# Four graph layers on one chip: the last attention's activation with its sign turned, long weights in pieces, new lists of order

## The chip, the cores and the metric

The kernel runs on the eight cores of one Trainium2 chip. Each core has a matrix engine (TensorE, PE in the profile, with its weight loads as PEld), VectorE (DVE), ScalarE (ACT), GpSimd (POOL) and SyncE (SP), which here only issues transfers. The engines work through lists of their own and meet by semaphores. The metric is the device time of the slowest core in microseconds, median of several runs.

## What is computed

The input is 64 graphs of 128 nodes with 256 features and one adjacency matrix. Four layers follow one another, each added to its input and normalised over the features:

```python
x = _layernorm(x + _L0_gnn_ref(...))   # one-head graph attention, leaky slope 0.2
x = _layernorm(x + _L1_gnn_ref(...))   # 8-head attention with q, k, v, out projections
x = _layernorm(x + _L2_gnn_ref(...))   # 4-head graph attention, elu, one-head graph attention, elu, FFN, layernorm
x = _layernorm(x + _L3_gnn_ref(...))   # degree * (x Wi + b) + adj (x Wj)
```

The place of the change is the third layer's second attention:

```python
    h = jax.nn.elu(_gat_heads(enc_inputs, adj, W_heads, a_heads))
    out = _gat_heads(h, adj, W_out[None], a_out[None])[:, 0]
    out = jax.nn.elu(out)
    ffn = jnp.maximum(out @ w1 + b1, 0.0) @ w2 + b2
    y = ffn + out
```

With a as the attention's result, elu(a) is max(a, min(exp(a), 1) - 1).

## The kernel before

Each core has 8 graphs, in four pairs (0 to 3). A pair owns two of the eight banks of PSUM (the tensor `ps`) and a fixed part of one arena in SBUF. Every product in full precision is made of three matrix products of a high and a low half (lines 272 to 274, helper `three`); the high half is written by ScalarE from PSUM (helper `high`, L529), the low half by VectorE (helper `low`, L855) or by GpSimd (L420, L475, L485). So each stage of a pair goes TensorE, ScalarE, VectorE or GpSimd, TensorE.

A stage has the same name on all engines: `wh_0`, `wh_1` (first projection), `g0a` to `g0c`, `pt0`, `av0` (first attention), `n0` (normalisation, VectorE's statistics and GpSimd's root), `x1T` (transpose), `q`, `k`, `v`, `s0` to `s3` (scores), `e`, `p`, `o` (softmax, transposed probabilities, values), `oT`, `wo`, `n1`, `x2T`, `er`, `g2a` to `g2d`, `gx` (third layer's first attention), `hT0` to `hT3` (its heads, with Relu, Exp and a maximum), `wh3_0`, `wh3_1` (48 products for each pair), `g3a` to `g3c`, `pt3`, `av3` (its second attention), `o3T`, `f1`, `f2` (FFN), `n2`, `n3`, `x3T`, `mm0`, `mm1`, `am`, `n4` (last layer), then the store. `stage.pair` is written as in wh3_1.3.

What each engine does in which order is written out by hand in the table `ORDER` (line 54): one list of stage.pair for each engine. There is no scheduler at run time. An engine that waits for something holds up all that stands behind it in its list, so what stands ahead of a late stage matters.

The places that the change and the prediction touch:

- `weight_high` (ScalarE, L523) writes the high half of a weight when its transfer has landed; `weight_low` (GpSimd, L400) the low half, one instruction for each weight. Wh and Wout have 2048 columns, W3 1024, the others 512. The semaphore W_lo counts these. TensorE waits for it in `ready`, and SyncE in `stack`.
- `stack` (SyncE, L350) issues twelve transfers inside SBUF for each pair, which lay q and k out for the scores, once q and k are written, v is done and some of the weights are split. s0 of the pair waits for them.
- `x0` is the split of a pair's input: ScalarE L570, then GpSimd L420. wh_0 of the pair waits for it.
- `product` (VectorE, L759) multiplies a weight with an attention vector; 16 such for Wh (stages Pa0 to Pa3) and 16 for Wout (Po0 to Po3), of 256 columns, all operands in SBUF.
- `av3`: ScalarE takes Exp of the two graphs' attention from PSUM into `ob`; VectorE takes the minimum with 1 and subtracts 1 in place (L1030), then the maximum with the scaled attention (L1033). `o3T` transposes `ob`, GpSimd adds b2 to it.
- `normed` (ScalarE, L561) applies a normalisation; `store` (SyncE, L355) sends a pair out when its second graph is done.

Of the kernel before, what the change touches and what calls it, by code (L numbers as in the profile page):

```python
# [47 lines left out]
SPLIT = {"W0": "W0", "Wq": "Wqkvo", "Wk": "Wqkvo", "Wv": "Wqkvo", "Wo": "Wqkvo", "Wh": "Wh", "Wout": "Wout", "w1": "W3", "w2": "W3", "W3": "W3"}  # L48

# [13 lines left out]
        W0.0 x0.0 x0.1 wh_0.0 wh_1.0 Wq.0 wh_0.1 g0b.0 Wk.0 wh_1.1 g0c.0 x0.2 pt0.0 Wv.0 g0b.1 Wo.0 g0c.1 wh_0.2 pt0.1 wh_1.2
        n0b.0 x1T.0 g0b.2 x0.3 Wh.0 q.0 g0c.2 k.0 n0b.1 wh_0.3 pt0.2 wh_1.3 v.0 x1T.1 g0b.3 q.1 g0c.3 Wout.0 pt0.3 v.1 k.1
        n0b.2 w1.0 x1T.2 e0.0 p0.0 e1.0 o0.0 w2.0 q.2 k.2 p1.0 e2.0 W3.0 v.2 o1.0 n0b.3 p2.0 x1T.3 e0.1 p0.1 e3.0 o2.0 e1.1
        o0.1 q.3 k.3 p3.0 e2.1 p1.1 v.3 o3.0 e0.2 o1.1 oT.0 e1.2 p0.2 e3.1 p2.1 p1.2 o0.2 p3.1 o2.1 n1b.0 o1.2 x2.0 e0.3 o3.1
        e2.2 x2T.0 oT.1 p0.3 p2.2 e3.2 er.0 e1.3 o0.3 o2.2 p3.2 p1.3 n1b.1 g2b0.0 x2.1 g2b1.0 x2T.1 o3.2 g2c0.0 o1.3 g2c1.0
        er.1 e2.3 oT.2 g2b0.1 g2d0.0 p2.3 g2d1.0 g2c0.1 e3.3 o2.3 gx0.0 p3.3 g2b1.1 n1b.2 gx1.0 g2c1.1 o3.3 x2T.2 g2d0.1 hT0.0
        hT1.0 g2d1.1 oT.3 hh0.0 er.2 gx0.1 hT2.0 hh1.0 x2.2 gx1.1 g2b0.2 hh2.0 hT3.0 hT0.1 hh3.0 g2b1.2 n1b.3 hh0.1 hT1.1 x2T.3
        g2c0.2 hT2.1 hh1.1 wh3_0.0 g2c1.2 er.3 hT3.1 hh2.1 wh3_1.0 hh3.1 g2b0.3 g3b.0 g2d0.2 g2c0.3 g2b1.3 g2d1.2 g3c.0 g2c1.3  # L70
        wh3_0.1 x2.3 wh3_1.1 pt3.0 g2d0.3 gx0.2 g2d1.3 gx1.2 g3b.1 av3.0 g3c.1 gx0.3 hT0.2 o3T.0 pt3.1 hT1.2 hh0.2 gx1.3 av3.1
        f1.0 f1h.0 hT2.2 hT0.3 hh1.2 hh0.3 o3T.1 hT3.2 hh2.2 hT1.3 hh3.2 hh1.3 f1.1 hT2.3 hT3.3 f1h.1 wh3_0.2 hh2.3 hh3.3
        wh3_1.2 g3b.2 n3b.0 g3c.2 wh3_0.3 pt3.2 wh3_1.3 x3T.0 g3b.3 av3.2 g3c.3 pt3.3 mm0.0 o3T.2 n3b.1 av3.3 f1.2 f1h.2 o3T.3
        mm1.0 x3T.1 f1.3 f1h.3 mm0.1 n3b.2 mm1.1 x3T.2 mm0.2 mm1.2 n3b.3 x3T.3 mm0.3 mm1.3 n4b.0 n4b.1 n4b.2 n4b.3""",
    "DVE": """
# [1346 lines left out]
```

## Time and profile before

| | us |
|---|---|
| median of 3 runs | 237.44 (236.64 to 238.05) |
| profiled execution | 236.29 |
| its span, slowest core | 234.5 (230.3 to 234.5 over the cores) |
| TensorE busy | 196.0, 84% |
| ScalarE busy | 172.6, 74% |
| VectorE busy | 168.1, 72% |
| GpSimd busy | 118.7, 51% |

The profile shows one execution on its slowest core. A line of a timeline is start, duration, engine, line of the kernel, operation, output and inputs by name, and in brackets the idle time ahead of it with what ended it. Ends of matrix products are modelled, so a run of them is best read by their starts.

### The profile page before, as it was taken

To read this page: it belongs to the slowest core of one execution; us is meant where nothing else is said; L and a number is where in the kernel's file an instruction comes from. 1 tells how busy PE (TensorE), PEld (TensorE's weight loads), DVE (VectorE), ACT (ScalarE), POOL (GpSimd) and SP (SyncE) were. 2 spreads that over 40 slices of the span, in tenths; PEclk is the share of its full clock that TensorE was granted. 3 is DMA by queue.
4 is the path that set the end of the run, shared out by engine and by line. 5 is a ranking of instruction groups with operands and counts; after the bars stand their busy time and mean duration, and the time that the engine had idled before them with its cause. 6 is when DMAs were issued, how large, how long until landed. Compare 5 with 4: busy or idle time off the path is not lost.

```text
span 234.5 us, 4229 instructions; the slowest of 8 cores (230.3 to 234.5 us)
## 1 busy us (share of the span) xinstructions
PE 196.0 (84%) x1383; PEld 179.5 (77%) x1392; DVE 168.1 (72%) x475; ACT 172.6 (74%) x505; POOL 118.7 (51%) x170
## 2 busy tenths in 40 slices
PE   0277887688799998999989999999999997877750
...
DMA packets 8486, 16.53 MB, mean 70 GB/s; under 512 B 1296, under 2 KB 3600, under 8 KB 7952
## 3 DMA queue, kind: packets, MB, share of 16 engines
...
## 4 chain that ended last, share of the span: by engine, by line
PE 60%; ACT 16%; DVE 9%; DMA 5%; SPq 4%; issue 3%; POOL 2%; ACTq 0%; POOLq 0%; DVEq 0%
PE ps L272 15%; PE ps L274 14%; PE ps L273 14%; ACT sm L612 4%; DMA xn<-in_x_n 4%; SPq L350 3%; PE ps L1122 3%; PE ps L1208 2%; ACT m L553 2%; PE ps L1234 2%; ACT pT_hi L529 2%; PE ps L1235 2%; PE ps L1219 2%; PE ps L1145 1%; DVE scrap L759 1%
## 5 line engine op out<-in xcount | busy, mean ns | idle before, releaser
L475 POOL TENSOR_TENSOR hT_lo<-he,hT_hi 128x512 fp32r<-128x512 f32 x16 | 20.7, 1306 | 11.8 <-ACT hT_hi L682 11.8
L612 ACT ACTIVATE sm<-ps,s1neg 128x128 f32<-128x128 f32 x64 | 23.0, 397 | 0.4 <-DVE s1neg L927 0.4
L272 PE MATMUL ps<-hT_lo,w_hi 128*128 128x256 f32 x64 | 18.4, 287 | 0.6 <-DVE hT_lo L855 0.6
L272 PE MATMUL ps<-w_lo,hT_hi 128*128 128x258 f32 x64 | 18.4, 288 | 0.0
L407 POOL TENSOR_TENSOR n_ve<-n_mv,eps_t 128x2 f32<-128x2 f32 x20 | 4.6, 230 | 27.3 <-DVE n_mv L874 27.3
L274 PE MATMUL ps<-w_hi,hT_hi 128*128 128x258 f32 x64 | 18.1, 283 | 0.0
L273 PE MATMUL ps<-w_hi,hT_lo 128*128 128x258 f32 x64 | 18.1, 282 | 0.0
L274 PE MATMUL ps<-hT_hi,w_hi 128*128 128x256 f32 x64 | 17.9, 280 | 0.0
L273 PE MATMUL ps<-hT_hi,w_lo 128*128 128x256 f32 x64 | 17.8, 279 | 0.0
L272 PE MATMUL ps<-w_lo,xT_hi 128*128 128x258 f32 x16 | 6.7, 421 | 11.9 <-POOL xT_lo L420 11.9
L449 POOL TENSOR_TENSOR onat<-onat,s1rec 128x128 f32<-128x128 f32 x16 | 6.5, 403 | 19.2 <-DVE s1rec L936 9.9
L1234 PE MATMUL ps<-vals,pT_lo 128*128 128x128 f32 x64 | 15.9, 286 | 0.2
L468 POOL TENSOR_TENSOR m<-m,top 128x512 f32<-128x512 f32 x8 | 8.3, 1042 | 15.3 <-DVE top L989 15.3
L1235 PE MATMUL ps<-vals,pT_hi 128*128 128x128 f32 x64 | 16.0, 286 | 0.0
L1009 DVE SCALAR_TENSOR_TENSOR he<-he,ps 128x512 f32<-128x512 f32 x16 | 10.9, 683 | 6.9 <-ACT he L529 6.9
L612 ACT ACTIVATION_READ_ACCUMULATOR sm<-ps,s1neg 128x1 f32 x64 | 15.2, 237 | 0.0
L529 ACT ACTIVATE pT_hi<-ps 128x512 fp32r<-128x512 f32 x16 | 9.7, 626 | 6.3 <-PE ps L1219 5.1
L1208 PE MATMUL ps<-stacks 96*128 96x128 f32 x64 | 13.0, 331 | 1.4 <-DMA stacks<-kq 1.4
L272 PEld LDWEIGHTS ps<-w_lo,xT_hi 128*128 128x128 f32 x16 | 4.7, 291 | 12.2 <-POOL xT_lo L420 12.2
L1234 PEld LDWEIGHTS ps<-vals,pT_lo 128*128 128x128 f32 x64 | 13.1, 204 | 0.9 <-issue 0.6
L1235 PEld LDWEIGHTS ps<-vals,pT_hi 128*128 128x128 f32 x64 | 13.0, 204 | 0.0
L272 PEld LDWEIGHTS ps<-hT_lo,w_hi 128*128 128x128 f32 x64 | 12.1, 188 | 0.8 <-issue 0.8
...
## 6 DMA issues: line engine op xcount, KB each, us to landing
...
xt<-in_x_t SPq DMA_DIRECT2D x4, 256.0 KB, 7.0
xn<-in_x_n SPq DMA_DIRECT2D x4, 256.0 KB, 10.0
...
```

The source lines that it names most:

```text
L272: nc.tensor.matmul(dst, a[0], b[1], start=start, stop=False)
L273: nc.tensor.matmul(dst, a[1], b[0], start=False, stop=False)
L274: return nc.tensor.matmul(dst, a[0], b[0], start=False, stop=stop)
L350: sp.dma_start(f(g.stacks[DH * j:DH * (j + 1), r:r + QS + 1:QS]), f(g.kq[DH * r:DH * (r + 1), which])) \
L468: nc.gpsimd.tensor_tensor(g.m2[:, b], g.m2[:, b], g.top2[:, 3, b].unsqueeze(2).to_broadcast([P, H2, P]), ALU.mult).then_inc(S["g2_pn"], 1)
L475: nc.gpsimd.tensor_tensor(g.hT[1][:, h], g.he[:, h % 2].rearrange("p (c n) -> p c n", c=C), f(g.hT[0][:, h]), ALU.subtract).then_inc(S["h_ ...
L529: ins = nc.scalar.activation(dst, src, func, **kw)
L612: last = nc.scalar.activation(g.sm[:, r], g.bank(u % 2, slice(r * P, (r + 1) * P)), ACT.Exp, bias=g.s1neg[:, u % 2, r:r + 1], accum_out=g. ...
L1009: V.scalar_tensor_tensor(g.he[:, h % 2], g.he[:, h % 2], -1.0, g.bank(h % 2), ALU.add, ALU.max).then_inc(S["h_f"], 1)
L1208: last = T_.matmul(g.bank(u % 2, slice(r * P, (r + 1) * P)), g.qs[:, r, t, node(b)], g.ks[:, r, t, node(b)], start=False, stop=r == R - 1)
L1234: T_.matmul(to, lo, values, start=True, stop=False)
L1235: last = T_.matmul(to, hi, values, start=False, stop=True)
```

## The change

Three edits.

1. In `av3` ScalarE makes relu(1 - exp(a)) after the Exp, one more pass in place over 512 columns. VectorE no longer has the minimum with 1; it takes the minimum of -a and that, which is -elu(a). For this it makes the negative reciprocal of the softmax sum in `g3c`. The sign is turned back where `ob` is read: ScalarE's `oT_` by scale -1, VectorE's by a fused operation, GpSimd's by a subtraction from b2.
2. GpSimd's low halves of Wh and Wout are made in four pieces each, of W3 in two. The counts of W_lo that are waited for follow. The store of a pair is issued graph by graph, each when its own half is normalised.
3. The lists of all engines but SyncE are new.

```diff
-        w1.0 o0.0 w2.0 W3.0 o1.0 o2.0 xr.3 o0.1 o3.0 o1.1 n1.0 ...
+        W0.0 x0.0 x0.1 g0s.0 Wq.0 g0s.1 x0.2 Wk.0 n0.0 g0s.2 xr.0 x0.3 Wv.0 n0.1 Wo.0 Wh.0 Wh.1 g0s.3 xr.1 Wh.2 n0.2 xr.2 Wh.3
...
+PIECES = {n: 1 if n not in ("Wh", "Wout", "W3") else 2 if n == "W3" else 4 for n in SPLIT}
+LOW = {n: sum(PIECES[m] for m in list(SPLIT)[:k + 1]) for k, n in enumerate(SPLIT)}
...
-                sp.wait_ge(S["W_lo"], list(SPLIT).index(("Wo", "Wh", "W3", "Wout")[g.i]) + 1)
+                sp.wait_ge(S["W_lo"], LOW[("Wo", "Wh", "W3", "Wout")[g.i]])
...
             def store(g):
-                sp.wait_ge(S["x4"], g.all)
-                sp.dma_start(out_v[g.i], g.xo[:]).then_inc(S["out"], 16)
+                for b in range(G):
+                    sp.wait_ge(S["x4"], g(b + 1, G))
+                    sp.dma_start(out_v[g.i][:, b], g.xo[:, b]).then_inc(S["out"], 16)
...
                     hi, lo, src = main(name)
+                    if PIECES[name] > 1:
+                        size = hi.shape[1] // PIECES[name]
+                        hi, lo, src = (t[:, g.i * size:(g.i + 1) * size] for t in (hi, lo, src))
                     nc.gpsimd.tensor_tensor(lo, src, f(hi), ALU.subtract).then_inc(S["W_lo"], 1)
...
-                nc.gpsimd.tensor_tensor(g.ob[:], g.ob[:], row["b2"], ALU.add).then_inc(S["ob"], 1)
+                nc.gpsimd.tensor_tensor(g.ob[:], row["b2"], g.ob[:], ALU.subtract).then_inc(S["ob"], 1)
...
                          scale=g.top3[:, 3, b:b + 1])
+                high("o3_e1", g.all, g.ob[:], g.ob[:], "o3_e", ACT.Relu, scale=-1.0, bias=1.0)
...
-                high("oT_hi", g.all, g.cT[0][:].rearrange("p c n -> p (c n)"), g.bank(1), "oT_ps")
+                high("oT_hi", g.all, g.cT[0][:].rearrange("p c n -> p (c n)"), g.bank(1), "oT_ps", scale=-1.0)
...
                 V.reciprocal(g.top3[:, 3], g.top3[:, 2]).then_inc(S["g3_r"], 1)
+                dve.wait_ge(S["g3_r"], g(1, 2))
+                V.tensor_scalar(g.top3[:, 2], g.top3[:, 3], -1.0, None, ALU.mult).then_inc(S["g3_r"], 1)
...
-                V.tensor_scalar(g.ob[:], g.ob[:], 1.0, -1.0, ALU.min, ALU.add).then_inc(S["o3_e1"], 1)
                 dve.wait_ge(S["o3_e1"], g.all)
                 for b in range(G):
-                    last = V.scalar_tensor_tensor(g.ob[:, b], g.bank(0, slice(b * D, (b + 1) * D)), g.top3[:, 3, b:b + 1], g.ob[:, b], ALU.mult,
-                                                  ALU.max)
+                    last = V.scalar_tensor_tensor(g.ob[:, b], g.bank(0, slice(b * D, (b + 1) * D)), g.top3[:, 2, b:b + 1], g.ob[:, b], ALU.mult,
+                                                  ALU.min)
```

How the lists differ is shown at three places. A row is the line of the kernel, the operation, and its output and inputs; the number at a name's end is the pair.

First, ScalarE at the start, from the first normalisation of pair 0 (xn_0) to its k (the second kq_0). `w_hi<-raw_Wh_1` is the high half of Wh, `xT_hi_3<-xt_3` the stage x0.3. Before:

```order
L561 ACTIVATE xn_0<-xn_0,n_off,n_rs 128x256 x2
L529 ACTIVATE x1T_hi_0<-ps 128x512
L529 ACTIVATE xt_2<-ps,top0 128x128 x2
L570 ACTIVATE xT_hi_3<-xt_3 128x512
L523 ACTIVATE w_hi<-raw_Wh_1 128x2048
L529 ACTIVATE kq_0<-ps,colsb 128x256 x2
L553 ACTIVATE xt_2,top0<-xt_2,top0 128x128 x2
L529 ACTIVATE kq_0<-ps,colsb 128x256 x2
```

and now:

```order
L568 ACTIVATE xn_0<-xn_0,n_off,n_rs 128x256 x2
L536 ACTIVATE xt_2<-ps,top0 128x128 x2
L536 ACTIVATE x1T_hi_0<-ps 128x512
L530 ACTIVATE w_hi<-raw_Wh_1 128x2048
L578 ACTIVATE xT_hi_3<-xt_3 128x512
L536 ACTIVATE kq_0<-ps,colsb 128x256 x2
L536 ACTIVATE wh_hi_3<-ps 128x258
L560 ACTIVATE xt_2,top0<-xt_2,top0 128x128 x2
L536 ACTIVATE kq_0<-ps,colsb 128x256 x2
```

The high half of Wh moved ahead of x0.3, and wh_0.3 (wh_hi_3) ahead of the attention of pair 2 and of k.0. TensorE's list changed likewise from `q.0 k.0 wh_0.3 wh_1.3 pt0.2 v.0` to `q.0 wh_0.3 k.0 pt0.2 v.0 wh_1.3`.

Second, VectorE at the same time, from the end of n0.0 to x1T.0 (x1T_lo_0). The rows of top0 and p0_lo_1 are g0c.1 and pt0.1, xn_1 is av0.1 and what follows it n0.1. Before:

```order
L874 BN_AGGR n_mv<-n_bn 128x2 x2
L887 RECIPROCAL top0<-top0 128x2
L889 TENSOR_SCALAR top0<-top0,valid 128x2
L855 TENSOR_TENSOR p0_lo_1<-ps,p0_hi_1 128x256
L855 TENSOR_TENSOR wh_lo_2<-ps,wh_hi_2 128x258 x2
L898 SCALAR_TENSOR_TENSOR xn_1<-ps,top0,xn_1 128x256 x2
L869 BN_STATS n_bn<-xn_1 128x6 x2
L872 MEMSET tick 128x1
L874 BN_AGGR n_mv<-n_bn 128x2 x2
L855 TENSOR_TENSOR x1T_lo_0<-ps,x1T_hi_0 128x512
```

and now:

```order
L883 BN_AGGR n_mv<-n_bn 128x2 x2
L864 TENSOR_TENSOR wh_lo_2<-ps,wh_hi_2 128x258 x2
L896 RECIPROCAL top0<-top0 128x2
L898 TENSOR_SCALAR top0<-top0,valid 128x2
L864 TENSOR_TENSOR p0_lo_1<-ps,p0_hi_1 128x256
L864 TENSOR_TENSOR x1T_lo_0<-ps,x1T_hi_0 128x512
L907 SCALAR_TENSOR_TENSOR xn_1<-ps,top0,xn_1 128x256 x2
```

The low halves of wh of pair 2 moved ahead of g0c.1 and pt0.1, and av0.1 with n0.1 behind x1T.0. Pa0.0 with its four products now stands between av0.1 and n0.1.

Third, ScalarE near the end, from wh3_0.3 on. x3d_3 with 128x128 are g3b.3 and g3c.3, ob_2 is av3.2, hid_hi_3 with 128x256 pt3.3, x3d_1 with 128x256 and hid_hi_1 are f1.1 and f1h.1. Before:

```order
L529 ACTIVATE wh3_hi_3<-ps 128x258
L529 ACTIVATE hid_hi_2<-ps 128x256
L529 ACTIVATE wh3_hi_3<-ps 128x258
L529 ACTIVATE cT_hi_0<-ps 128x512
L529 ACTIVATE x3d_3<-ps,top3 128x128 x2
L529 ACTIVATE ob_2<-ps,top3 128x256 x2
L553 ACTIVATE x3d_3,top3<-x3d_3,top3 128x128 x2
L529 ACTIVATE hid_hi_3<-ps 128x256
L529 ACTIVATE hid_hi_0<-ps 128x256
```

and now:

```order
L536 ACTIVATE wh3_hi_3<-ps 128x258
L536 ACTIVATE hid_hi_2<-ps 128x256
L536 ACTIVATE x3d_1<-ps,colsb 128x256 x2
L536 ACTIVATE x3d_3<-ps,top3 128x128 x2
L725 ACTIVATE hid_hi_1<-x3d_1 128x512
L536 ACTIVATE ob_2<-ps,top3 128x256 x2
L536 ACTIVATE ob_2<-ob_2 128x512
L560 ACTIVATE x3d_3,top3<-x3d_3,top3 128x128 x2
L536 ACTIVATE cT_hi_0<-ps 128x512
L536 ACTIVATE hid_hi_3<-ps 128x256
L536 ACTIVATE cT_hi_2<-ps 128x512
L536 ACTIVATE ob_3<-ps,top3 128x256 x2
```

f1.1 and f1h.1 moved in between wh3_1.3 and g3c.3, av3.2 has its second pass there, and mm0.0 (the last row before) moved behind. TensorE's list changed in the same way: before `f1.1 hT3.3 wh3_0.2 wh3_1.2 f2.1 g3a.2 wh3_0.3 pt3.2 wh3_1.3 x3T.0 av3.2 g3a.3 mm0.0 pt3.3`, now `hT3.3 wh3_0.2 wh3_1.2 o3T.1 wh3_0.3 g3a.2 wh3_1.3 pt3.2 f1.1 g3a.3 av3.2 x3T.0 f2.1 pt3.3`.

## Rows read from the trace of the kernel before

**Rows 1.** The page: busy time, share and instructions; slices in tenths; the chain by engine.

```profile
PE 196.0 (84%) x1383; PEld 179.5 (77%) x1392; DVE 168.1 (72%) x475; ACT 172.6 (74%) x505; POOL 118.7 (51%) x170
...
PE   0277887688799998999989999999999997877750
...
PE 60%; ACT 16%; DVE 9%; DMA 5%; SPq 4%; issue 3%; POOL 2%; ACTq 0%; POOLq 0%; DVEq 0%
```

**Rows 2.** Stretches: PE, PEld, DVE, ACT, POOL busy (instructions), clock, DMA share, GB/s.

```profile
30.00:60.00 30.00, 24.28 (x189) 22.57 (x191) 28.32 (x100) 25.23 (x71) 22.32 (x22) 1.00 0.52 126
60.00:71.00 11.00, 10.60 (x52) 9.96 (x52) 9.36 (x33) 6.16 (x28) 1.20 (x2) 0.53 0.64 144
...
88.00:119.00 31.00, 28.81 (x214) 25.86 (x216) 24.09 (x60) 30.55 (x121) 13.36 (x23) 1.00 0.01 2
...
150.00:180.00 30.00, 30.00 (x233) 28.59 (x232) 20.90 (x42) 27.64 (x66) 16.32 (x16) 1.00 0.01 1
...
193.00:213.00 20.00, 16.27 (x103) 13.29 (x103) 14.38 (x40) 11.13 (x28) 10.63 (x15) 1.00 0.01 2
```

**Rows 3.** ScalarE timeline, 28 to 33 us: start, duration, line, operation; idle before.

```profile
28.69 0.60 ACT L529 ACTIVATE x1T_hi<-ps 128x512 fp32r<-128x512 f32 x1 [0.75 <-PE ps L1122]
...
29.68 0.64 ACT L570 ACTIVATE xT_hi<-xt 128x512 fp32r<-128x512 f32 x1
30.20 1.93 ACT L523 ACTIVATE w_hi<-raw_Wh 128x2048 fp32r<-128x2048 f32 x1
32.01 0.84 ACT L529 ACTIVATE kq<-ps,colsb 128x256 fp32r<-128x256 f32 x2
```

**Rows 4.** VectorE timeline, 25 to 30 us.

```profile
25.68 0.42 DVE L855 TENSOR_TENSOR p_lo<-ps,p_hi 128x256 fp32r<-128x256 f32 x1
...
26.85 0.43 DVE L855 TENSOR_TENSOR wh_lo<-ps,wh_hi 128x258 fp32r<-128x258 f32 x1 [0.42 <-ACT wh_hi L529]
27.31 0.88 DVE L898 SCALAR_TENSOR_TENSOR xn<-ps,top,xn 128x256 f32<-128x256 f32 x2
...
29.32 0.69 DVE L855 TENSOR_TENSOR x1T_lo<-ps,x1T_hi 128x512 fp32r<-128x512 f32 x1
```

**Rows 5.** Timelines of the stacks' issues on SyncE and of their first user.

```profile
36.40 7.81 SPq L350 DMA_DIRECT2D stacks<-kq  x12
...
46.20 0.75 PE L1208 MATMUL ps<-stacks 96*128 96x128 f32 x4 [1.43 <-DMA stacks<-kq]
```

**Rows 6.** Line 759 by form (ns min/median/max), then GpSimd's timeline.

```profile
L759 DVE CUSTOM_DVE_ANT_0 scrap<-raw_Wh,att_h x16: 414/418/1517, 30.3 to 44.3; 128x256 f32<-128x256 f32 x16
...
L759 DVE CUSTOM_DVE_ANT_0 scrap<-raw_Wout,att_out x16: 394/420/2601, 52.4 to 69.4; 128x256 f32<-128x256 f32 x16
...
30.40 1.43 POOL L420 TENSOR_TENSOR xT_lo<-xt,xT_hi 128x512 fp32r<-128x512 f32 x1 [0.43 <-ACT xT_hi L570]
...
36.83 4.58 POOL L400 TENSOR_TENSOR w_lo<-raw_Wh,w_hi 128x2048 fp32r<-128x2048 f32 x1
...
58.44 2.36 POOL L400 TENSOR_TENSOR w_lo<-raw_W,w_hi 128x1024 fp32r<-128x1024 f32 x1 [1.29 <-ACT w_hi L523]
```

**Rows 7.** Lines by form: count, busy us, mean ns, idle before.

```profile
L529 ACT ACTIVATE he<-he 128x512 f32<-128x512 f32 x16 | 10.1, 633 | 0.5
...
L1030 DVE TENSOR_SCALAR ob<-ob 128x512 f32<-128x512 f32 x4 | 1.7, 427 | 1.4 <-ACT ob L529 1.4
```

**Rows 8.** TensorE timeline at three places, and the page's row of the stores.

```profile
117.99 0.35 PE L272 MATMUL ps<-hT_lo,w_hi 128*128 128x256 f32 x1 [0.59 <-DVE hT_lo L855]
...
191.90 0.28 PE L272 MATMUL ps<-w_lo,hT_hi 128*128 128x258 f32 x1
...
196.36 0.44 PE L1324 MATMUL ps<-ident,x3d 128*128 128x128 f32 x2 [0.45 <-ACT x3d L553]
...
206.12 0.28 PE L272 MATMUL ps<-cT_lo,w_hi 128*128 128x256 f32 x1
...
out_x<-xo SPq DMA_DIRECT2D x4, 256.0 KB, 2.2
```

More of the change, by code:

```diff
@@ L61 @@
-        g3s.2 n3.0 n2.1 n3.1 g3s.3 x3T.0 o3T.2 f1h.2 x3T.1 o3T.3 n2.2 f1h.3 n3.2 x3T.2 n2.3 n3.3 n4.0 x3T.3 n4.1 n4.2 n4.3""",
-    "ACT": """
[L63 to L74, printed above, removed]
```

86 lines of the change are left out of this document (51 added, 35 removed).

## The prediction

> **What bounds the kernel now.** I read the page first, then the table of stretches, then the timelines of the engines around the places that the new lists touch. The page gives TensorE 84% of the span and no other engine over 74%, and it is TensorE that holds 60% of the chain that ended last [rows 1]. The slices show that this is three different kernels in a row: a start in which TensorE has gaps, a middle in which it has none, and an end in which it falls to seven and five tenths. The stretches say what stands behind each [rows 2]. From 30 to 60 us VectorE is busy 28.3 of 30 and TensorE 24.3: VectorE sets the pace, with the head of each pair's attention queued behind it. From 60 to 71 the granted clock is 0.53 of full, so its lower level for nearly all of it, and TensorE is full although little work is done. From 88 to 119 ScalarE is busy 30.55 of 31. From 150 to 180 TensorE has no gap at all, and ScalarE is at 27.6 of 30. From 193 on nobody is full (TensorE 16.3 of 20): pair 3's chain from its last product of wh3 to its store is pure latency. A change of order is worth something only in the first and the last of these; in the middle it moves work about without removing any.
>
> I write stage names as the lists do, wh3_1.3 being the stage wh3_1 of pair 3. The profiled execution took 236.29 us, its span of 234.5 and 1.8 around it, and lies 1.15 under the median of 237.44. The sum is made against 236.29 and the difference then put on the median.
>
> **The start of the lists, H.** ScalarE's list puts the high half of Wh (1.93 us) ahead of x0.3, which was the other way round. Before, x0.3 began at 29.68 and Wh followed at 30.20 [rows 3]. Now x1T.0 still ends at about 29.7 and Wh runs to 31.6, so x0.3 ends near 32.3 and GpSimd's low part, 1.43 us as at 30.40 [rows 6], near 33.7. At the same time TensorE's list takes wh_0.3 between q.0 and k.0, where k.0 stood. TensorE is through with q.0 at about 31.6, ScalarE's copy of q having begun at 32.01 [rows 3], and so waits some 2 us for x0.3, with k.0, v.0 and all of pair 0's attention queued behind. Stage v.0 then ends near 37.9, and the twelve stack transfers, which started at 36.40 on its heels and whose landing TensorE waited for until 46.20 [rows 5], start near 38.2. That is +1.8 by TensorE's path. VectorE's path gives more. Before, VectorE did g0c.1 and pt0.1 (the p_lo row of 0.42 and two small ones, some 0.7 together) ahead of wh_lo_2, in time that it had, and av0.1 with n0.1 from 27.31 to the x1T row at 29.32, 2.0 us of work, while TensorE and ScalarE prepared x1T.0 [rows 4]. Now wh_lo_2 comes first and VectorE idles for it, and av0.1 and n0.1 stand behind x1T.0. These 2.0 us and the 0.7 of g0c.1 and pt0.1 are added to an engine that idles 1.7 in the next 30 us [rows 2], so up to 2.7, and about 0.3 more since x1T.0 itself is a little late. The second path is nearer to what sets the pace here, so of 1.8 to 3.0 I take H = +2.8. Nothing before 88 us can give it back, since TensorE is full as soon as it has been fed; the clock's fall at 60 us follows on a stretch in which TensorE waited and need not get shorter.
>
> **Pieces of the long weights, C.** GpSimd's low half of Wh is one instruction of 4.58 us, and becomes four of about 1.15 [rows 6]. Of the 32 long products of VectorE at L759 most take 0.42, but one took 1.52 and one 2.60 us, when GpSimd had an instruction under way that began with it (1.43 us from 30.40, 2.36 us from 58.44) [rows 6]. So a collision costs what is left of GpSimd's instruction: 1.1 and 2.2 us here. W3 in two pieces halves the second one, -1.0; if no product meets a piece -2.2, and if several do, it is a loss (below). C = -1.0. The pieces' extra issues are nothing beside GpSimd's idle half. Wh's and Wout's single instructions met no such product before, so their pieces gain nothing there; a piece also lets n0.2 and xr.1 pass, but xr.2, which now stands ahead of Wh's last piece, waits for n0b.2, and the stacks of pair 1 need that piece. I count that inside H.
> The Trainium skill (SBUF — State Buffer, SBUF: two separate sides) says that VectorE and GpSimd share a port pair as an exclusive lock, held for the whole instruction by whoever starts first. That speaks against pieces as much as for them: each new piece is a new start that can hold up one more product. By that rule the four pieces of Wh, if each met a product, would cost up to what the one instruction lasts, 4.58 us by the row, where the one-off collision costs 2.2.
>
> **The changed activation, A.** ScalarE gets one pass over 128x512 for each pair, VectorE loses one and gets a multiply over two columns. The pass in place `he<-he` takes 633 ns; the removed row takes 427 [rows 7]. In pair 3's chain the one replaces the other, +0.2, and the small multiply is done while ScalarE is at work. For pairs 0 and 1 it falls between 150 and 180 us, where ScalarE has only 2.4 us left of 30 [rows 2] and TensorE is full: two passes, 1.27 us, bounded by 0 (they fit in the gaps) and by 1.3 (they don't). The list is also 2.7 us of TensorE's work further ahead there, so ScalarE is asked for more, and I take +0.4. A = +0.6. The signs of oT_ and the subtraction on GpSimd are the same passes as before: 0.
>
> **Middle, M.** TensorE waits 0.59 us at 117.99 for gx1.0's low part before hT0.0 [rows 8]. ScalarE's list has n1b.2 and x2T.2 behind gx1.0 and hT0.0 instead of ahead, so this wait can go; the two then come later, between 119 and 150, where ScalarE has some 2 us. 0 to -0.6; M = -0.4.
>
> **The end, T.** Ahead of the end of wh3_1.3 TensorE's list no longer has f1.1, f2.1 and pt3.2, that is 26 products. From 150 to 180 us TensorE made 233 in 30 us [rows 2], 0.129 each, so wh3_1.3 ends 3.3 us earlier than now, where its last part stood at 191.90 [rows 8]. But the three are then in front of pair 3: f1.1 ahead of g3a.3, and f2.1, which waits for f1h.1 on GpSimd, ahead of pt3.3, which stands at 196.36 in the rows [rows 8]. On ScalarE f1.1, f1h.1 and av3.2, now with its extra pass, stand ahead of g3c.3. Counted from the end of wh3_1.3 that makes pt3.3 start 7.0 us after it, where it was 4.2; av3.3, held on VectorE by n2.1, comes 2.9 later as well. It is f1.3, at 206.12 in the rows [rows 8], that is reached earlier: 15.8 us after, where it was 13.9, so net -1.4. From there VectorE's list has n2b.2 and n3.2 ahead of f2.3 (+0.5), mm0.1 ahead of n2b.3, and am.2 stands between mm0.3 and mm1.3 on TensorE and waits for VectorE (+0.8). Of 3.3 us nothing is left by that count; between 0 and -1.4 I take T = -0.3.
>
> **The store, S.** Each pair goes out as two transfers of 128 KB, the first 0.5 us earlier; the last one leaves when the whole did before. The row has 2.2 us to landing for 256 KB [rows 8]. Between nothing and a quarter of that, S = -0.1. The Trainium skill (DMA: Bandwidth & Descriptors, Anatomy of one DMA) puts about 2.0 us of a transfer down to a part that does not shrink with its size; by that rule S would be no more than -0.2 too.
>
> Sum: 2.8 - 1.0 + 0.6 - 0.4 - 0.3 - 0.1 = +1.6 us, 237.9 beside the profiled 236.29, and **239.0 us** as a median.
>
> **Rivals.**
> First, the end pays. If H is small and what wh3_1.3 gains goes through as far as f1.3 shows it (-1.4) with VectorE's relief of 0.43 us twice in the end, the sum is H +0.8, C -1.0, A +0.4, M -0.6, T -1.9, S -0.2 = -2.5, **234.9**. For it: the end is latency, and 3.3 us of it start earlier. Against: in the new lists everything that was taken out stands in pair 3's way again, and H must go too. It decides at whether pt3.3 follows wh3_1.3 by under 5 us.
> Second, the start is swallowed. TensorE has 5.7 us of gaps between 30 and 60 [rows 2], and if these take up all but 1.0 of H, the sum is -0.2: **237.2**. Against: those gaps are waits for VectorE and the stacks, which are late as well.
> Third, the lock and the clock go wrong together. Pieces of Wout, w1, w2 and W3 stand in one row on GpSimd. If three products of L759 meet one each (0.8 us a time) and C is so +1.4 instead of -1.0, the sum is +4.0: **241.4**. The same comes from 4.8 us more at the lower clock: TensorE does half the work there, 2.4 us. For it: TensorE waits more in the stretch ahead of the fall. It decides in the L759 row's largest value and the stretch's mean clock.
> That ScalarE's Relu would need another table, so that the new pass cost more than it says, I leave out: Relu and Exp already alternate sixteen times in the stages hT, and the Exp after each Relu takes the 633 ns of the row [rows 7].
>
> **How the numbers follow.** Forecast 0.43, the end pays 0.24, swallowed 0.19, lock and clock 0.14. The forecast's own range, with H from 1.8 to 3.0 and A, M, T and S at their ends, is 237.7 to 240.4. A measurement of this kernel can tell about 0.5%, 1.2 us, from no change. The first rival is faster, with a little from beside it: 0.27. The second, and the third of the forecast's range that lies under 238.6, are the same: 0.28. Slower is the rest of the forecast and the third rival: 0.45. The range for 8 in 10 takes in most of the first and the third rival: 235.0 to 241.6.
>
> **What would show it.** H: stacks of pair 0 issued near 38.2 instead of 36.4, and TensorE waiting about 2 us for xT_lo at 32 us. C: the largest L759 row under 1.7 us. A: rows of about 630 ns for Relu in place on ob, ScalarE over 28.5 busy of 30 between 150 and 180. M: no wait ahead of hT0.0. T: TensorE's last wh3 product about 3.3 less H ahead of 191.90, and pt3.3 7 us later. S: the two last stores 0.5 apart and a last landing of 2.0 to 2.2. The prediction is wrong if the stacks of pair 0 start where they did, or if pt3.3 comes soon after wh3_1.3.

## The result and the profile after

The changed kernel takes 240.92 us (median of 4 runs, 240.21 to 242.63), the kernel before 237.41 beside it (236.64 to 238.05). The ratio is 1.016, 95% interval 1.010 to 1.022: slower by about 3.8 us (3.5 between the two medians), where +1.6 was forecast. Times here and below are medians of all runs, and the ratios leave out runs in which the cores of one die were slower than the others. The profiled execution took 240.99 us with a span of 239.0 on core 1. That core is not typical: the spans of the eight cores have a median of 236.4 us, before 232.3.

The page of the changed kernel, busy time and TensorE's slices:

```profile
PE 196.1 (82%) x1392; PEld 181.4 (76%) x1392; DVE 166.9 (70%) x475; ACT 174.7 (73%) x509; POOL 119.2 (50%) x177
...
PE   0357876798899799998899999999999996886860
```

The same work is done in more time [rows 1]. The stretches of core 1 (columns as in [rows 2]):

```profile
30.00:60.00 30.00, 23.44 (x153) 21.58 (x153) 25.71 (x88) 18.93 (x54) 18.88 (x24) 0.83 0.37 93
60.00:71.00 11.00, 10.03 (x81) 9.18 (x79) 10.17 (x29) 9.91 (x35) 9.21 (x10) 1.00 0.44 101
...
150.00:180.00 30.00, 30.00 (x234) 28.71 (x233) 18.23 (x37) 27.75 (x75) 14.05 (x14) 1.00 0.01 1
193.00:213.00 20.00, 16.60 (x123) 14.91 (x121) 13.68 (x41) 14.64 (x38) 11.69 (x18) 1.00 0.01 2
```

TensorE makes 153 products between 30 and 60 us where it made 189; the clock of 0.83 is this core's own. Core 5, at the full clock from 24 to 76 us, is the better witness of the start. Its timelines, first ScalarE (answers to [rows 3]; the last row is k.0's high half), then TensorE:

```profile
26.36 0.60 ACT L536 ACTIVATE x1T_hi<-ps 128x512 fp32r<-128x512 f32 x1
26.84 1.93 ACT L530 ACTIVATE w_hi<-raw_Wh 128x2048 fp32r<-128x2048 f32 x1
28.65 0.64 ACT L578 ACTIVATE xT_hi<-xt 128x512 fp32r<-128x512 f32 x1
...
33.16 0.84 ACT L536 ACTIVATE kq<-ps,colsb 128x256 fp32r<-128x256 f32 x2
```
```profile
30.68 0.39 PE L275 MATMUL ps<-w_lo,xT_hi 128*128 128x258 f32 x1 [1.26 <-POOL xT_lo L427]
```

The order is the one foreseen, and TensorE waits for xT_lo. On VectorE (answers to [rows 4, 6]) av0.1 and n0.1 now stand behind x1T.0, at 27.60 and 30.84, as foreseen. What was not foreseen are the long ones among the products for the attention rows (now at L768), with GpSimd beside them:

```profile
27.00 0.69 DVE L864 TENSOR_TENSOR x1T_lo<-ps,x1T_hi 128x512 fp32r<-128x512 f32 x1 [1.32 <-ACT x1T_hi L536]
27.60 0.87 DVE L907 SCALAR_TENSOR_TENSOR xn<-ps,top,xn 128x256 f32<-128x256 f32 x2
...
30.84 0.74 DVE L878 BATCH_NORM_STATS2 n_bn<-xn 128x6 f32<-128x256 f32 x2
...
33.21 0.42 DVE L768 CUSTOM_DVE_ANT_0 scrap<-raw_Wh,att_h 128x256 f32<-128x256 f32 x1
...
33.56 1.50 DVE L768 CUSTOM_DVE_ANT_0 scrap<-raw_Wh,att_h 128x256 f32<-128x256 f32 x1
...
34.99 1.50 DVE L768 CUSTOM_DVE_ANT_0 scrap<-raw_Wh,att_h 128x256 f32<-128x256 f32 x1
...
36.76 0.86 DVE L923 SCALAR_TENSOR_TENSOR kq<-ps,colsb,kq 128x256 fp32r<-128x256 f32 x2
```
```profile
30.59 1.49 POOL L407 TENSOR_TENSOR w_lo<-raw_Wqkvo,w_hi 128x512 fp32r<-128x512 f32 x1
...
33.30 1.48 POOL L407 TENSOR_TENSOR w_lo<-raw_Wqkvo,w_hi 128x512 fp32r<-128x512 f32 x1
34.74 2.87 POOL L407 TENSOR_TENSOR w_lo<-raw_Wh,w_hi 128x512 fp32r<-128x512 f32 x2
```

A product that starts while one of GpSimd's weight pieces is under way ends some 0.3 us after that piece: the product of 33.56 at 35.06, the piece of 33.30 at 34.78. The one at 29.42, also 1.50, is the meeting with x0.3's low half that the kernel before has too. Behind them stands k.0's low half, at 36.76, which the stacks wait for. ScalarE was through with its high half at 34.00 (33.16 + 0.84), but VectorE, without a gap of over 0.04 us from 27.00 on, reached it 2.8 us later. So on this core VectorE's list sets when the stacks go out, and TensorE's wait of 1.26 is hidden behind it; on the other seven cores it is the same. SyncE issued them (answer to [rows 5]) at

```profile
37.84 2.65 SPq L353 DMA_DIRECT2D stacks<-kq  x4
```

which is 11.5 us after x1T_hi on ScalarE (37.84 - 26.36); before it was 7.7 (36.40 - 28.69, [rows 3, 5]).

At the end, on core 1: TensorE's last product of wh3, the transposes of pt3.3, and the products of f1.3 (answers to [rows 8]), then ScalarE's new pass and the page's row of the stores:

```profile
194.30 0.28 PE L277 MATMUL ps<-w_hi,hT_hi 128*128 128x258 f32 x1
...
201.06 0.38 PE L1334 MATMUL ps<-ident,x3d 128*128 128x128 f32 x2
...
209.56 0.28 PE L275 MATMUL ps<-cT_lo,w_hi 128*128 128x256 f32 x1
```
```profile
L536 ACT ACTIVATE ob<-ob x4: 629/632/633, 165.0 to 204.4; 128x512 f32<-128x512 f32 x4
```
```profile
out_x<-xo SPq DMA_DIRECT2D x8, 128.0 KB, 1.7
```

### The profile page after: what moved, and what is told of

It is laid out like the page before. It is cut to its first block and busy times, and to the rows that moved or that the text cites. A ratio compares the mean times of both kernels' runs of the same rounds, so it can differ in the third digit from the quotient of the medians.

```text
span 239.0 us, 4253 instructions; the slowest of 8 cores (234.7 to 239.0 us)
## 1 busy us (share of the span) xinstructions
PE 196.1 (82%) x1392; PEld 181.4 (76%) x1392; DVE 166.9 (70%) x475; ACT 174.7 (73%) x509; POOL 119.2 (50%) x177
## 3 DMA queue, kind: packets, MB, share of 16 engines
HBM read 8.92 MB, written 1.05 MB: 42 GB/s over the span
## 5 line engine op out<-in xcount | busy, mean ns | idle before, releaser
L414 POOL TENSOR_TENSOR n_ve<-n_mv,eps_t 128x2 f32<-128x2 f32 x20 | 4.2, 209 | 29.9 <-DVE n_mv L883 29.8
L275 PE MATMUL ps<-hT_lo,w_hi 128*128 128x256 f32 x64 | 18.4, 288 | 0.0
L277 PE MATMUL ps<-w_hi,hT_hi 128*128 128x258 f32 x64 | 18.1, 282 | 0.0
L276 PE MATMUL ps<-w_hi,hT_lo 128*128 128x258 f32 x64 | 18.1, 282 | 0.0
L275 PE MATMUL ps<-w_lo,xT_hi 128*128 128x258 f32 x16 | 6.3, 395 | 12.3 <-POOL xT_lo L427 12.3
L275 PEld LDWEIGHTS ps<-w_lo,xT_hi 128*128 128x128 f32 x16 | 4.1, 255 | 12.8 <-POOL xT_lo L427 12.8
L620 ACT ACTIVATION_READ_ACCUMULATOR sm<-ps,s1neg 128x1 f32 x64 | 13.8, 216 | 0.0
L1229 PE MATMUL ps<-ident,sm 128*128 128x128 f32 x64 | 10.9, 296 | 2.2 <-ACT sm L620 2.2
L864 DVE TENSOR_TENSOR hT_lo<-ps,hT_hi 128x512 fp32r<-128x512 f32 x16 | 10.3, 686 | 3.3 <-ACT hT_hi L536 3.2
## 6 DMA issues: line engine op xcount, KB each, us to landing
raw_Wout<-in_weights SPq DMA_DIRECT2D x1, 1024.0 KB, 18.5
raw_W<-in_weights SPq DMA_DIRECT2D x1, 1024.0 KB, 20.1
```

The lines of the kernel that those rows point to most:

```text
L275: nc.tensor.matmul(dst, a[0], b[1], start=start, stop=False)
L276: nc.tensor.matmul(dst, a[1], b[0], start=False, stop=False)
L277: return nc.tensor.matmul(dst, a[0], b[0], start=False, stop=stop)
L620: last = nc.scalar.activation(g.sm[:, r], g.bank(u % 2, slice(r * P, (r + 1) * P)), ACT.Exp, bias=g.s1neg[:, u % 2, r:r + 1], accum_out=g. ...
L864: V.tensor_tensor(dst, src, f(high_), ALU.subtract).then_inc(S[name], 1)
L1229: last = T_.transpose(g.bank(b, slice(r * P, (r + 1) * P)), g.sm[:, r], ident[:])
```

## Where the time went, stretch by stretch

The lists name the stages, so every stage can be found in each core's timelines. This table gives the time from the first instruction of one stage to that of the next (on TensorE; av3.3 on VectorE; the last column to the end of GpSimd's n4.3), in us, as the median of the eight cores of one profiled execution. In the kernel before, av3.3 on VectorE begins with the minimum that the others no longer have, so for the price of the activation the two rows around av3.3 are to be read together. act, old, head and tail are the four experiments of the first group below, called act_only, old_lists, head_old and tail_new.

| from .. to | before | after | act | old | head | tail |
|---|---|---|---|---|---|---|
| x1T.0 .. s0.0 | 18.1 | 22.0 | 18.1 | 18.1 | 19.8 | 18.1 |
| s0.0 .. s0.1 | 13.3 | 13.5 | 12.9 | 13.0 | 13.2 | 13.2 |
| s0.1 .. wo.0 | 21.7 | 21.6 | 21.7 | 19.2 | 21.6 | 18.6 |
| wo.0 .. hT0.0 | 36.5 | 36.4 | 36.6 | 36.5 | 36.5 | 36.5 |
| hT0.0 .. av3.0 | 39.4 | 39.3 | 39.4 | 39.4 | 39.3 | 39.4 |
| av3.0 .. wh3_1.3 | 31.9 | 28.7 | 32.9 | 32.8 | 28.7 | 29.8 |
| wh3_1.3 .. av3.3 | 11.2 | 13.7 | 12.2 | 11.8 | 13.7 | 13.7 |
| av3.3 .. f1.3 | 5.5 | 4.3 | 6.0 | 5.2 | 4.3 | 4.3 |
| f1.3 .. end | 24.8 | 27.0 | 24.8 | 24.8 | 26.6 | 26.9 |

Two things make a stretch differ between cores of one execution. One is the lower level of the clock, which comes on some cores and not on others; the other is how many products were held up, read below.

## The experiments

All times of the first four stand beside 236.91 us for the kernel before, those of the second four beside 236.69.

**act_only.** Only the activation, on the lists of before:

```
-                V.tensor_scalar(g.ob[:], g.ob[:], 1.0, -1.0, ALU.min, ALU.add).then_inc(S["o3_e1"], 1)
+                high("o3_e1", g.all, g.ob[:], g.ob[:], "o3_e", ACT.Relu, scale=-1.0, bias=1.0)
...
-                ... g.top3[:, 3, b:b + 1], g.ob[:, b], ALU.mult, ALU.max)
+                ... g.top3[:, 2, b:b + 1], g.ob[:, b], ALU.mult, ALU.min)
```

> The kernel before with only the changed activation: Relu on ScalarE, the minimum and the second column on VectorE, the changed signs; lists, whole weights and the single store as before. Theory A (the start costs the time, by its order and by VectorE's products that meet GpSimd's pieces): the activation costs what step A says, +0.6 us, so 237.4 to 238.2 beside 237.4 of the kernel before; ScalarE near 28.0 of 30 between 150 and 180 us. Rival B (the added pass on ScalarE is what costs the time, where TensorE waits for ScalarE): 239.5 to 241.

Measured: 238.61 us, ratio 1.0084 (1.0049 to 1.0119), so +2.0 us by the ratio (+1.7 between the medians). It lies between the two expectations. The table shows +1.0 up to wh3_1.3, where the two extra passes of pairs 0 and 1 fall, and +0.6 on to av3.3 on cores at the full clock (11.8), less 0.3 from there to f1.3 (5.2). The rest is the clock. On cores 1 and 7 f1.3 came 5.2 us after av3.3; on the other six, 5.9 to 6.3, and av3.3 itself 0.2 to 0.5 later. Core 1 and core 4 around that place:

```profile
196.00:200.00 4.00, 3.95 (x28) 3.44 (x27) 2.25 (x5) 3.73 (x8) 0.54 (x1) 1.00 0.00 2
```
```profile
197.00:200.00 3.00, 3.00 (x15) 3.00 (x15) 1.41 (x3) 2.47 (x6) 0.64 (x1) 0.50 0.01 3
```

On core 4 the granted clock was 0.50, the lower level of 1.2 GHz, in a stretch that the kernel before passed at the full clock on all cores. It fell after TensorE had been waiting in pair 3's chain (busy 8.21 of 10 us on core 4 from 190 to 200). That the activation's longer chain is what brings the fall is likely: it came on six cores of eight here and on three in old_lists, which has the same activation and lists at this place, against none in the kernel before; it was not tried apart.

**old_lists.** The changed code with the lists of before, the pieces in a row where the whole stood:

```
- ... n0.1 xr.1 g0s.3 Wh.0 n0.2 xr.2 Wout.0 n0.3 w1.0 o0.0 w2.0 W3.0 o1.0
+ ... n0.1 xr.1 g0s.3 Wh.0 Wh.1 Wh.2 Wh.3 n0.2 xr.2 Wout.0 Wout.1 Wout.2 Wout.3 n0.3 w1.0 o0.0 w2.0 W3.0 W3.1 o1.0
```

> The changed kernel, activation, pieces and split store, with the lists of the kernel before; each piece stands in a row where the whole weight stood. Theory A: everything that costs is in the lists, so +0.6 for the activation, -0.1 for the store and -1.0 to +1.0 for the pieces: 236.5 to 238.5. Rival C (the pieces themselves cost, wherever they stand, since each is one more start that can hold up a product of VectorE): 239 to 241, with several L759 rows over 1.0 us in pair 0's and pair 1's products.

Measured: 236.32 us, ratio 0.998 (0.995 to 1.001): Theory A, 0.2 under its range, and no cost of the lists left. Against act_only the pieces and the split store are worth 2.3 us. The table puts this into the stretch from s0.1 to wo.0. VectorE's product beside W3 on GpSimd, core 0 of act_only, then of old_lists:

```profile
57.26 2.60 DVE L760 CUSTOM_DVE_ANT_0 scrap<-raw_Wout,att_out 128x256 f32<-128x256 f32 x1
...
60.00:71.00 11.00, 10.11 (x62) 9.64 (x60) 8.89 (x34) 7.07 (x31) 1.47 (x3) 0.69 0.64 145
```
```profile
56.82 1.52 DVE L768 CUSTOM_DVE_ANT_0 scrap<-raw_Wout,att_out 128x256 f32<-128x256 f32 x1
...
60.00:71.00 11.00, 10.93 (x86) 10.49 (x85) 10.02 (x37) 9.35 (x40) 2.40 (x4) 0.91 0.64 145
```

The product is 1.08 us shorter, step C's -1.0 on the spot, and TensorE makes 86 products instead of 62 in the next 11 us, at a mean clock of 0.91 instead of 0.69. Four cores of this execution had no lower clock at all between s0.1 and wo.0 and took 18.4 to 19.4 us for it; core 2, whose clock was 0.54, took 21.7, as before, and cores 4 and 7, with 6.8 and 10.2 us of lower clock, 21.3 and 21.6. There the shorter collision gives nothing back. It pays where the lower clock stays away or, as on core 0, ends after 3.4 us (18.5): then 2.3 to 3.3 us in all. No lower clock at all was seen on four cores of eight here and on four in tail_new below, and on none in the kernel before or in act_only. That W3's pieces do it and not those of Wh or Wout is argued from the place; it was not run apart.

**head_old.** The lists of before up to TensorE's s0.0, the changed ones behind it (ScalarE's as a sample):

```
-        W0.0 x0.0 x0.1 wh_0.0 wh_1.0 Wq.0 g0b.0 wh_0.1 ... g0b.2 x1T.0 Wh.0 x0.3 q.0 wh_0.3 g0c.2 k.0 ...
+        W0.0 x0.0 x0.1 wh_0.0 wh_1.0 Wq.0 wh_0.1 g0b.0 ... x1T.0 g0b.2 x0.3 Wh.0 q.0 g0c.2 k.0 n0b.1 wh_0.3 ...
```

> The changed kernel with the lists of the kernel before up to TensorE's s0.0 (VectorE through pt0.3, ScalarE through Wout.0, GpSimd through n0.3 with the pieces in a row), and the changed lists from there on. Theory A: the start is given back, stacks of pair 0 issued near 36.4 us again, and 3 to 4 us are won: 236.5 to 238.0. Rival D (the loss is in the lists behind it, the end above all): 239.5 to 241, with the stacks at 36.4 all the same.

Measured: 236.86 us, ratio 1.001 (0.998 to 1.004) where the changed kernel has 1.016. With the start given back the loss is gone. The lists between the start and av3.0 are not free, though: from s0.1 to wo.0 this version takes 21.6 us, where old_lists takes 19.2 and tail_new 18.6. The stretch to s0.0 is 18.1 us on core 5 (18.7 on core 4); on the six cores with a lower clock in it, it is 19.7 to 20.1, as on core 5 of the kernel before (19.6). So 1.5 us of the gain was not to be had on those cores in this execution.

**tail_new.** The changed lists only from av3.0 on:

```
 ... wh3_1.1 pt3.0 g3b.1 ... av3.0        (before's up to here, the changed ones behind)
+ ... f1.1 g3b.3 f1h.1 av3.2 g3c.3 x3T.0 pt3.3 o3T.2 av3.3 f1.2 f1h.2 o3T.3 mm0.0 ...
```

> The changed kernel with the lists of the kernel before up to av3.0 (about 170 us) and the changed lists only behind it. Theory A with T = -0.3: 0.3 below old_lists, so 236.3 to 238.2; the last product of wh3 some 3 us earlier, nothing of it left at f1.3. If the end pays: 1.4 to 2.0 below old_lists. Rival D (the end costs): over 1 us above old_lists.

Measured: 235.92 us, ratio 0.9964 (0.992 to 1.001), 0.40 under old_lists in the same group: step T's -0.3. The table gives -3.0, +1.9, -0.9 and +2.1 against old_lists, nothing together: what wh3_1.3 gains is given back. It is the fastest version run, and its interval still holds 1.

The second group asks what it is in the start. Theory: TensorE's wait for x0.3 (path 1), VectorE's order (path 2), or products held up.

**x03_first.** Path 1 undone:

```
-ACT  Wh.0 x0.3 q.0 wh_0.3 g0c.2 k.0      PE  q.0 wh_0.3 k.0      DVE  wh_0.3 k.0
+ACT  x0.3 Wh.0 q.0 g0c.2 k.0 wh_0.3      PE  q.0 k.0 wh_0.3      DVE  k.0 wh_0.3
```

> The changed kernel; in its lists x0.3 stands ahead of the high half of Wh on ScalarE again, and wh_0.3 behind k.0 on TensorE, ScalarE and VectorE (the first path of step H alone undone). The stretch from TensorE's x1T.0 to s0.0 is 18.1 us in the kernel before and 22.0 in the changed one on cores without a lower clock in it. If TensorE's wait for x0.3 sets it: 19.5 to 20.2. If VectorE's path does (av0.1, n0.1, g0c.1, pt0.1 behind the wait for wh_lo_2): 21.5 to 22.0, since VectorE stays late. Time 239.0 by the first, 240.5 by the second.

Measured: 241.01 us, ratio 1.0195 (1.015 to 1.024); stretch 22.0 to 22.9. Nothing is won with path 1 undone, so VectorE's path alone is enough for the loss. Core 1, from TensorE's x1T.0 to k.0's low half on VectorE and the stacks:

```profile
28.10 0.66 PE L1132 MATMUL ps<-ident,xn 128*128 128x128 f32 x4 [0.58 <-ACT xn L568]
```
```profile
39.28 0.87 DVE L923 SCALAR_TENSOR_TENSOR kq<-ps,colsb,kq 128x256 fp32r<-128x256 f32 x2
```
```profile
40.36 5.79 SPq L353 DMA_DIRECT2D stacks<-kq  x9
```

The stacks go out 12.3 us after x1T.0 (40.36 - 28.10), as in the changed kernel (12.2 on core 5), though TensorE is through with k.0 2.3 us sooner. VectorE again has no gap; a fourth product costs it 0.4. All eight cores had a lower clock in the stretch, but four of them, core 1 among these, only after the stacks had gone out.

**av01_first.** Path 2 undone:

```
-DVE  n0.0 wh_0.2 wh_1.2 g0c.1 pt0.1 x1T.0 av0.1 Pa0.0 n0.1      PE  wh_1.2 g0a.2 x1T.0 av0.1
+DVE  n0.0 g0c.1 pt0.1 wh_0.2 wh_1.2 av0.1 n0.1 x1T.0 Pa0.0      PE  wh_1.2 av0.1 g0a.2 x1T.0
```

> The changed kernel; g0c.1, pt0.1 stand ahead of wh_0.2 and av0.1, n0.1 ahead of x1T.0 on VectorE again, and av0.1 ahead of g0a.2 on TensorE (the second path of step H alone undone). Same stretch: by VectorE's path 19.3 to 20.2, with 1.8 left for TensorE's wait for x0.3; by TensorE's path 21.5 to 22.0. By the rival that VectorE's Pa products are what is late, because they meet GpSimd's pieces of Wh: 20.5 to 21.5 with three or more L768 or L759 rows over 1.0 us before s0.0.

Measured: 241.14 us, but over four runs from 236.44 to 252.74, so no ratio is given and only cores of its one profiled execution are compared. It is the most telling profile of the study. On cores 1 to 7 the stretch took 19.2 to 19.6 us, on core 0, with the same program, 23.8. With path 2 undone VectorE stands idle for 1.4 us on cores 3 to 7, waiting for ScalarE's q.0 and k.0: here path 1 is what is left, and it costs 1.7 (below). VectorE's products of core 0, then of core 3:

```profile
29.68 1.48 DVE L768 CUSTOM_DVE_ANT_0 scrap<-raw_Wh,att_h 128x256 f32<-128x256 f32 x1
31.09 1.50 DVE L768 CUSTOM_DVE_ANT_0 scrap<-raw_Wh,att_h 128x256 f32<-128x256 f32 x1
33.64 0.41 DVE L768 CUSTOM_DVE_ANT_0 scrap<-raw_Wh,att_h 128x256 f32<-128x256 f32 x1
33.98 1.49 DVE L768 CUSTOM_DVE_ANT_0 scrap<-raw_Wh,att_h 128x256 f32<-128x256 f32 x1
35.41 1.50 DVE L768 CUSTOM_DVE_ANT_0 scrap<-raw_Wh,att_h 128x256 f32<-128x256 f32 x1
36.84 1.47 DVE L768 CUSTOM_DVE_ANT_0 scrap<-raw_Wh,att_h 128x256 f32<-128x256 f32 x1
```
```profile
31.02 1.12 DVE L768 CUSTOM_DVE_ANT_0 scrap<-raw_Wh,att_h 128x256 f32<-128x256 f32 x1
32.08 0.41 DVE L768 CUSTOM_DVE_ANT_0 scrap<-raw_Wh,att_h 128x256 f32<-128x256 f32 x1
32.42 0.41 DVE L768 CUSTOM_DVE_ANT_0 scrap<-raw_Wh,att_h 128x256 f32<-128x256 f32 x1
32.77 0.41 DVE L768 CUSTOM_DVE_ANT_0 scrap<-raw_Wh,att_h 128x256 f32<-128x256 f32 x1
```

Core 0 loses 5.3 us in five products, core 3 0.7 in one. GpSimd's two rows of Wv and Wo are nearly the same on both, 30.84 and 33.69 on core 0, 30.58 and 33.63 on core 3: on core 3 the products of Pa1.0 ran in the gap between them and were through at 33.18. On core 0 Pa0.0 had begun 3.1 us after x1T.0, behind an idle time of 1.05 us that a transfer ended, and on the others 1.9 to 2.6 after it. The two products held up (29.68, 31.09) then made VectorE late for that gap, and three more were held up. A stall so begets the next one. The Trainium skill (SBUF — State Buffer, SBUF: two separate sides) describes an exclusive lock on the port pair that the two engines share, taken by whoever starts first and held for the whole instruction; the rows agree, 1.08 us at a time.

**both_first.** Both paths undone, GpSimd's list as changed:

```
 the edits of x03_first and of av01_first together
```

> The changed kernel with the edits of both paths of step H undone, GpSimd's list and the pieces left as changed. By two paths alone: the stretch is 18.1 to 18.5 us again and the time 237.0 to 237.8. By the rival that the pieces' order on GpSimd (Wv, Wo, Wh.0, Wh.1 in a row before g0s.3) costs by itself: 19.3 to 20.5, time 238.5 to 239.5.

Measured: 241.14 us, ratio 1.023 (1.015 to 1.031); stretch 22.3 to 25.7, with five products held up (5.1 us) on most cores. The order of VectorE, ScalarE and TensorE at these places is the old one again, and the kernel is no faster. My first theory, that the order on these engines is the whole loss, falls here: its part is won back, as the table below shows, but with GpSimd's Wv, Wo, Wh.0 and Wh.1 behind x0.3, VectorE's Pa0.0 and Pa1.0 run beside them all and lose 2 us more than in the changed kernel.

**whole.** Wh and Wout whole again, W3 in two pieces, lists as changed:

```
-PIECES = {n: 1 if n not in ("Wh", "Wout", "W3") else 2 if n == "W3" else 4 for n in SPLIT}
+PIECES = {n: 2 if n == "W3" else 1 for n in SPLIT}
-POOL ... Wo.0 Wh.0 Wh.1 g0s.3 xr.1 Wh.2 n0.2 xr.2 Wh.3 Wout.0 Wout.1 Wout.2 n0.3 Wout.3
+POOL ... Wo.0 g0s.3 xr.1 n0.2 xr.2 Wh.0 Wout.0 n0.3
```

> The changed kernel with Wh and Wout formed whole by GpSimd again, at the places of Wh.3 and Wout.0; W3 stays in two pieces, all other lists as changed. If the pieces of Wh lock VectorE's Pa products: the long rows before s0.0 are fewer and the stretch is 20.5 to 21.0 instead of 22.0, time 239.5. If the start is a matter of order alone: 22.0 and 240.9, or 22.5 and more if one whole instruction of 4.58 us is met by a product.

Measured: 242.04 us, ratio 1.024 (1.019 to 1.029). Both expectations are half right: without Wh.0 beside Pa1.0 one stall goes and the stretch is 20.9, but the next stretch, s0.0 to s0.1, grows from 13.5 to 17.1. In it a product now meets Wout whole, and the products lose 3.3 us instead of 1.1; the other 1.4 of the growth were not traced. Core 2:

```profile
54.07 3.71 DVE L767 CUSTOM_DVE_ANT_0 scrap<-raw_Wout,att_out 128x256 f32<-128x256 f32 x1
```
```profile
53.31 4.18 POOL L406 TENSOR_TENSOR w_lo<-raw_Wout,w_hi 128x2048 fp32r<-128x2048 f32 x1
```

**The account of the start.** Taking from each product what it has over 0.42 us, and comparing with before, where one product lost 1.1:

| kernel | path 1, path 2 as | lost in products, us | sum | stretch read |
|---|---|---|---|---|
| before | before, before | 1.1 | | 18.1 |
| av01_first, core 3 | changed, before | 0.7 | fixes the 1.7 | 19.4 |
| after | changed, changed | 3.3 | 22.0 | 22.0 |
| av01_first, core 0 | changed, before | 5.3 | 24.0 | 23.8 |
| whole | changed, changed | 2.2 | 20.9 | 20.9 |
| x03_first | before, changed | 3.7 | 22.4 | 22.4 |
| both_first, cores 5, 6 | before, before | 5.3 | 22.3 | 22.4, 22.3 |

The second row gives the price of the order: 19.4 - 18.1 and the 0.4 that its products lost less, 1.7. The sum is 18.1, plus 1.7 where either path is as changed, plus what the products lost over 1.1. So the two paths run side by side. Each alone costs the 1.7, together they cost no more, and only with both undone is it gone.

Which of them is waited for in the changed kernel, the timeline of core 5 tells: VectorE's. From x1T.0's low half to k.0's VectorE needs 9.8 us (36.76 - 27.00), before 5.7. Of the 4.0 more, av0.1 and n0.1 are 1.7, wh_0.3's low half ahead of k.0's is 0.3, and the longer products are 2.0. About 0.3 of it is swallowed, since before it was v.0, a little behind k.0's low half, that the stacks waited for last.

The lower clock has no term in the sum. What it costs depends on where it falls: 1.5 on core 5 of the kernel before (19.6 against 18.1, the fall at 27.5), 0.3 on core 4 of the changed one (the fall at 40.0, after the stacks had gone out at 39.2), and 0.7 to 4.6 on the other cores of both_first, which took 22.8 to 25.7 with 3.4 to 16.6 us of it. On cores 5 and 6 of both_first, which had it too, nothing of it shows.

## Why the prediction was right, and where it was wrong

**Slower, 240.9 in a range of 235.0 to 241.6**, and slower was the likeliest of the three outcomes. But the forecast's 239.0 is 1.9 short, its own range of 237.7 to 240.4 does not hold the result, and the third rival's 241.4 is nearer. The kernel lost more than twice what was forecast, and the wide range held it because it had room for that rival. The start's 3.9 us is the whole difference: the other stretches of the table add up to +0.2.

**H, 2.8:** right in its mechanism, too large. Both paths are there, and VectorE's is the one that is waited for, as judged. ScalarE's order and TensorE's wait of 1.26 us (about 2 was said) would cost about as much, but are hidden behind it. What the order costs is 1.7: VectorE has 1.7 more for av0.1 and n0.1 (2.0 said) and 0.3 for wh_0.3. The 0.7 of g0c.1 and pt0.1 did not add: VectorE is through with them at 25.67 on core 5, and idles 1.32 ahead of x1T.0's low half. The start as a whole lost 3.9; the 2.2 beside H are in the next step.

**C, -1.0:** this is the step that failed. Its size at W3 is right (2.60 to 1.52). But the sentence "Wh's and Wout's single instructions met no such product before, so their pieces gain nothing there" asked only which old collisions shrink. It did not lay GpSimd's new list beside VectorE's: Wv, Wo, Wh.0 and Wh.1 now stand between x0.3 and g0s.3, where GpSimd had a gap of 1.8 us ahead of xr.1, just as Pa0.0 and Pa1.0 run. Two more products were held up, +2.2, and at W3 -1.1: C = +1.1. Only one of the two met a new piece, Wh.0, and whole without it takes 1.1 less there; the other met Wo, one instruction as before at a new place in the list, for which the forecast had no term. The third rival had this mechanism and price (three products, C = +1.4), at Wout, w1, w2 and W3 instead of here, and 0.14 was too little for it. The sign named for C, no product over 1.7 us, held all the same: it looks at the longest meeting, and the number of them was what changed.

**The clock:** the forecast had no term for it apart from the rival. Two places. From s0.1 to wo.0 the stretch takes as long as before (21.6), with a lower clock on every core between 61 and 88 us, although it took 2.5 less in old_lists with the same pieces. The new start is not the reason, since head_old, with the old start, takes 21.6 as well. So the lists between s0.0 and av3.0 lose here what the pieces had won; which place in them does it was not tried. And at the end a fall near 217 us came on seven cores of eight, where f1.3 to the end took 26.8 to 27.0; on core 1, without it, 26.2. That is 0.8 us.

Core 0 of the changed kernel ahead of that fall and in it:

```profile
213.00:217.00 4.00, 1.61 (x10) 1.08 (x9) 3.84 (x15) 1.48 (x3) 2.13 (x6) 0.97 0.00 0
217.00:220.50 3.50, 3.50 (x12) 2.95 (x12) 3.12 (x10) 0.60 (x2) 1.32 (x5) 0.55 0.00 0
```

**A, 0.6:** right in place, too small. The new pass takes 632 ns as said, in act_only +1.0 to wh3_1.3 (0.4 said) and +0.6 in pair 3's chain less 0.3 to f1.3 (0.2 said), and about 0.7 more by the clock. It adds up to the 2.0 measured. In the changed kernel no core had that fall near 198 us.

**M, -0.4:** the wait of 0.6 us ahead of hT0.0 went, here and in head_old; the stretch that ends there is only 0.1 to 0.2 shorter.

**T, -0.3:** held, through its parts. wh3_1.3 comes 3.2 earlier counted from av3.0 (3.3 said; by the end's lists alone, tail_new against old_lists, 3.0); pt3.3 stands 201.06 - 194.30 = 6.8 us after the last wh3 product (7.0 said), f1.3 15.3 after (15.8 said), and f1.3 to the end is 1.4 longer at the full clock (1.3 said). By the table everything from av3.0 on is -0.5 without the clock; but that holds 1.3 for the activation and -1.1 that the lists ahead of av3.0 bring (28.7 against tail_new's 29.8 up to wh3_1.3), so T itself is -0.7. With the fall near 217 us nothing is left of it in tail_new's table, and tail_new's time is -0.4.

**S, -0.1:** the row has 1.7 us to landing instead of 2.2, more than the quarter of -0.1 and under the 2.0 to 2.2 named as its sign; nothing in the comparisons can tell 0.5 us of it apart. The part of about 2.0 us that the prediction took from the Trainium skill (DMA: Bandwidth & Descriptors, Anatomy of one DMA) does not hold for this store: a whole transfer took 1.7. That section is on transfers that GpSimd issues, and these are SyncE's.

Of the signs, the stacks started later than said, TensorE waited, the largest product from W3 was under 1.7, the Relu took 632 ns, no wait stood ahead of hT0.0. ScalarE between 150 and 180 us was at 27.75 on core 1, under the 28.5 that was to show step A, and at 28.3 to 28.6 on the others.

**Still open.** Whether GpSimd's list alone cures the start: a version with Wv and Wo early and Wh's pieces behind g0s.3 was not run, nor one with the old activation, the pieces, the old lists and the new end, which by these parts would be the one to try against both kernels. Nor is it known which part of the lists between s0.0 and av3.0 costs 2.4 us ahead of wo.0.
